# A decoder layer on one core: a re-ordered front, interleaved score stationaries, paired folds, and 128-column relative-value products

**Trace summary.** One profiled execution on the slowest core, in us unless ns is written; L12 is line 12 of the kernel. 1 busy time (PEld: TensorE's weight loads), 2 busy tenths in 40 slices (PEclk: granted clock), 3 DMA queues, 4 the chain that ended last, 5 costly groups with the idle time before them and its releaser, 6 DMA issues.

```text
span 850.3 us, 20072 instructions
## 1 busy us (share of the span) xinstructions
PE 717.5 (84%) x7718; PEld 519.4 (61%) x7718; DVE 566.9 (67%) x1537; ACT 475.4 (56%) x1283; POOL 219.0 (26%) x317
## 2 busy tenths in 40 slices
PE   4870798798997999888989999989969999999744
PEld 2540466476665666665667676775846777777534
DVE  4750596786775788767688888734655677777533
ACT  2650587686675767766677776633225555555311
POOL 2100013114024444544321312100330021122235
PEclk9995799999999999999999999999989999999968
DMA  7889844747469668995594462484326011000061
GB/s 249 291 160 167 282 108 127 222 148 216 151 197 232 195 198 253 204 312 160 161 277 154 141 199 64 109 253 155 92 109 238 13 38 38 24 32 34 30 233 41
DMA packets 111469, 134.06 MB, mean 158 GB/s; under 512 B 12732, under 2 KB 100957, under 8 KB 110736
## 3 DMA queue, kind: packets, MB, share of 16 engines
q1 hardware_dynamic: 104400, 114.41, 45.8%
q0 software_dynamic: 6976, 18.39, 8.0%
HBM read 78.11 MB, written 57.14 MB: 159 GB/s over the span
## 4 chain that ended last, share of the span: by engine, by line
PE 60%; DVE 7%; DMA 7%; ACT 6%; issue 5%; POOL 2%; SPq 0%; POOLq 0%; DVEq 0%; ACTq 0%
PE ps L1559 10%; PE ps L1758 8%; PE ps L1721 8%; PE ps L1580 8%; PE ps L1597 6%; PE ps L1548 4%; DMA bias<-rel 4%; ACT prob L903 3%; PE ps L1449 2%; PE ps L1737 2%; PE ps L1610 2%; PE ps L1695 2%; DMA xin<-slots 2%; DVE far L1122 1%; DMA rel<-rel_out 1%
## 5 line engine op out<-in xcount | busy, mean ns | idle before, releaser
L903 ACT ACTIVATE prob<-ps,low 128x1024 f32<-128x1024 f32 (+7 forms) x256 | 190.9, 756 | 24.7 <-DVE low L1126 24.2
L1559 PE MATMUL ps<-idf,prob 128*128 128x128 f32 x1152 | 176.1, 281 | 6.6 <-DVE pT L1138 3.7
L1559 PEld LDWEIGHTS ps<-idf,prob 128*128 128x128 f32 x1152 | 130.3, 143 | 34.6 <-issue 19.1
L917 ACT COPY bandT<-ps 128x384 f32<-128x384 f32 (+3 forms) x192 | 91.8, 478 | 99.1 <-PE ps L1559 97.8
L1548 PE MATMUL ps<-k,q 96*128 96x512 bf16 (+3 forms) x384 | 105.3, 332 | 19.8 <-ACT prob L903 17.5
L729 POOL TENSOR_SCALAR_AFFINE_SELECT bandT<-bandT 128x512 f32<-128x512 f32 x48 | 30.5, 636 | 342.9 <-PE ps L1580 342.9
L1126 DVE CUSTOM_DVE_ANT_0 ps<-ps,bias,far 128x384 f32<-128x384 f32 x160 | 100.1, 626 | 5.7
L1122 DVE TENSOR_REDUCE far<-ps 128x1 f32<-128x640 f32 (+4 forms) x160 | 88.3, 552 | 21.8 <-PE ps L1548 13.6
L987 ACT ACTIVATE xp<-ps,xlow 128x77 f32<-128x77 f32 x256 | 78.8, 362 | 32.6 <-DVE xlow L1267 32.6
L1138 DVE COPY pT<-ps 128x512 f32<-128x512 f32 (+3 forms) x132 | 72.3, 547 | 35.2 <-PE ps L1559 34.2
L855 ACT COPY rel_out<-ps 128x512 f32<-128x512 f32 (+1 forms) x128 | 71.9, 565 | 31.1 <-DMA rel<-rel_out 26.5
(11 more groups left out here) (160 smaller groups left out, 1073.9 us busy)
## 6 DMA issues: line engine op xcount, KB each, us to landing
bias<-rel SPq DMA_DIRECT2D x48, 768.0 KB, 6.0
rel<-rel_out SPq DMA_DIRECT2D x56, 512.0 KB, 4.2
q<-qparts POOLq DMA_DIRECT2D x78, 64.0 KB, 4.5
slots<-blank SPq DMA_DIRECT2D x1, 4112.0 KB, 14.1
rel<-border POOLq DMA_DIRECT2D x2, 2048.0 KB, 9.3
bias<-rel SPq DMA_DIRECT2D x8, 512.0 KB, 5.0
qparts<-parts SPq DMA_DIRECT2D x8, 384.0 KB, 4.0
kparts<-parts SPq DMA_DIRECT2D x8, 384.0 KB, 5.8
```

The lines of the kernel that those rows point to most:

```text
L903: nc.scalar.activation(probs_of(n, 0, (i + 1) * P), score(n), ACT.Exp, bias=low[:, h % 4:h % 4 + 1], scale=-1.0).then_inc(s_exp, 1)
L917: ins = nc.scalar.copy(to, ps[:, T_BANK + bank, (a - k0) * P:(z - k0) * P].rearrange("p (k n) -> p k n", n=P))
L1559: mm = pe.transpose(ps[:, T_BANK + bank, (kb - k0) * P:(kb - k0 + 1) * P], probs_of(n, kb * P, (kb + 1) * P), idf[:, :])
```

**Timings so far.**

| what | value |
|---|---|
| median of three runs | 852.1 us |
| the profiled execution | 852.16 us, span 850.3 us |
| PE busy | 717.5 us (84%) |
| VectorE (DVE) busy | 566.9 us (67%) |
| ScalarE (ACT) busy | 475.4 us (56%) |
| GpSimd (POOL) busy | 219.0 us (26%) |
| chain of waits, by engine | PE 60%, DVE 7%, DMA 7%, ACT 6%, issue 5% |
| ACT idle before the copies to `rel_out` (L855) | 31.1 us, 26.5 of them ended by the DMA `rel<-rel_out` |
| PE busy from 100 to 560 us (the steps) | 412.5 us of 460 |

**Reference program.**

```
Q, K, V = proj(Wq), proj(Wk), proj(Wv)                 # 16 heads of 16
scores = (Q K^T + einsum('bhqd,qkd->bhqk', Q, pek[idx])) / 4     # idx from k - q
attn   = softmax(where(causal, scores, -inf))
out    = attn V + einsum('bhqk,qkd->bhqd', attn, pev[idx])
x = x + out Wo^T
# cross-attention folded ahead: G = Wq_h K_h^T and U = V_h Wo_h for each of 16 heads
```

**Modification.** It has four parts. In the front, the third bf16 term is computed on GpSimd in place of VectorE, the order of the engines' work in a group is changed, the transfers for step 0 are issued before the stores of the last eight parts, and GpSimd's transfers of `pvt` and the second padding come after all four groups. The stacks q6, k6 and p6 hold term n at partitions n, n+6, n+12, ... in place of 16 neighbouring ones. In the fold, two units whose weights lie in the upper and the lower 64 rows are computed alternately, into two banks. Relative values take eight queries with a stationary of 128 columns in place of two products of four queries with 64 columns each; `pick` then reads 512 columns in place of 256 and `fold_values` has four products of 512 columns in place of eight of 256. `collected(st)` names unused places of x1 and v_b that replace the tile oTs.

```diff
 def load_q(eng, st):
-        eng.dma_start(q6[n * HD:(n + 1) * HD, st % 3, :, :], ...
+        eng.dma_start(q6[n:STACK:SLOTS, st % 3, :, :], ...
 def load_k(eng, part, first=0, past=len(K_SLOTS)):
-        eng.dma_start(k6[n * HD:(n + 1) * HD, :, at:at + k1 - k0], ...
+        eng.dma_start(k6[n:STACK:SLOTS, :, at:at + k1 - k0], ...
 # SP
     load_q(sp, 0)
-    store_parts(8)
     for u in (2, 3, 6, 7):
         sp.wait_ge(s_parts[u], 16)
-    load_k(sp, 0)
-    store_parts(9)
-    load_q(sp, 1)
-    store_parts(10)
+    load_k(sp, 0, 0, 3)
     write_rel(0, 0)
-    store_parts(11)
+    load_k(sp, 0, 3, 6)
     write_rel(0, 1)
-    store_parts(12)
     write_rel(0, 2)
     sp.wait_ge(s_pad[0], 32)
     read_bias(0, 0)
-    store_parts(13)
     write_rel(0, 3)
     for c in range(1, QUADS):
         read_bias(0, c)
+    load_q(sp, 1)
     load_q(sp, 2)
-    for u in range(14, 16):
+    for u in range(8, 16):
         store_parts(u)
 # GpSimd (taken off VectorE)
+def lowest(u):
+    pool.wait_ge(s_mid, u + 1)
+    nc.gpsimd.tensor_tensor(parts[:, u % PARTS, 2, :], rest[:, u % 2, :], parts[:, u % PARTS, 1, :], ALU.subtract)
 # PE, in each group of the front
-    for j in range(4): ...project...
+    project(g, 0); project(g, 1); project_values(g, 0); project(g, 2); project(g, 3)
     turn_normalised(g + 1)
-    for half_g in range(2): ...values...
+    project_values(g, 1)
 # PE, relative values, for a in range(4)
-    for e in range(2):
-        q = 8 * (4 * g + a) + 4 * e
-        pe.matmul(ps[64 * e:64 * e + 64, bank, a * 64:(a + 1) * 64],
-                  pvt[:, blk, (P - 4 - q) * HD:(P - q) * HD], bandT[:, banded(st, blk + 1), :, q:q + 4], ...)
+    q = 8 * (4 * g + a)
+    pe.matmul(ps[:, bank, a * P:(a + 1) * P],
+              pvt[:, blk, (P - 8 - q) * HD:(P - q) * HD], bandT[:, banded(st, blk + 1), :, q:q + 8], ...)
 # VectorE, pick
-    picked[:, :, 16 * g:16 * g + 16], ps[:, bank, 0:256], diag_sb
+    picked[:, :, 32 * g:32 * g + 32], ps[:, bank, :], own
 # PE, fold
-def fold_unit(n): ...one unit, its heads one after the other...
+def fold_pair(n):
+    for at in range(len(units[n][2])):
+        for n_ in (n, n + 1):
+            ...the product of head hs[at] of unit n_, rows 0:64 or 64:128 by the head's parity...
```

More of the change, by code:

```diff
@@ L26 @@
 K_SLOTS = (0, 1, 2, 0, 1, 0)
-SLOT_RUNS = ((0, 3), (3, 5), (5, 6))
-STACK = len(Q_SLOTS) * HD
+SLOTS = len(Q_SLOTS)
+STACK = SLOTS * HD
 BAND = 3 * P
@@ L99, in decoder_layer @@
         pvt = sb("pvt", [P, PV_BLOCKS, P * HD], F32, att)
-        picked = sb("picked", [P, HEADS, P // 2], F32, att)
-        oTs = sb("oTs", [P, BANK], F32, att)
+        picked = sb("picked", [P, HEADS, P], F32, att)
+        border = picked[:, 0:2, :]
         early = ExitStack()
@@ L130, in decoder_layer @@
         diag_sb = sb("diag_sb", [P, HEADS * 4], F32, att)
+        own = sb("own", [P, HEADS, 8], F32, att)
         fold_sb = sb("fold_sb", [P, 2, VW], F32, att)
@@ L150, in decoder_layer @@
         g_sb = sb("g_sb", [P, KC, BATCH, XK], F32, late)
-        sb("to_picked_end", [P, 192], F32, late)
-        sb("at_oTs", [P, BANK], F32, late)
+        sb("to_picked_end", [P, 1216], F32, late)
         oT = sb("oT", [P, 2, KC, BANK], F32, late)
@@ L410, in decoder_layer, with collected @@
             far_no.append(counted)
+        def collected(st):
+            if st <= 5:
+                return x1[:, 3:5, 0:D]
+            if st <= LAST - 2:
+                return v_b[:, TPB - 2:TPB, 0:D]
+            return x1[:, TILES - 2:TILES, 0:D]
         def merges(st, c):
@@ L460, in decoder_layer, with unit_bank @@
         CK = BATCH * NCTX
-        PER_GROUP = (XUNITS - XU) // GROUPS
-        def g_units(g):
-            return range(XU + g * PER_GROUP, XU + (g + 1) * PER_GROUP)
+        def unit_bank(n):
+            if XKV <= n < XU:
+                return (S_BANK + 2, T_BANK)[(n - XKV) // 2 % 2] + n % 2
+            return S_BANK + 2 + n % 2
         xq_w, xo_w = bias[:, 0:INNER // P, 0:D], bias[:, INNER // P:2 * INNER // P, 0:D]
@@ L489, in unit_copies @@
             what = units[n]
-            bank = ps[:, S_BANK + 2 + n % 2, :]
+            bank = ps[:, unit_bank(n), :]
             if what[0] in "kv":
@@ L525, in load_k @@
                 src = kparts.ap()[K_SLOTS[n]].rearrange("(h d) n -> d h n", d=HD)
-                eng.dma_start(k6[n * HD:(n + 1) * HD, :, at:at + k1 - k0], src[:, :, k0:k1]).then_inc(s_k[part], 16)
+                eng.dma_start(k6[n:STACK:SLOTS, :, at:at + k1 - k0], src[:, :, k0:k1]).then_inc(s_k[part], 16)
         def load_of(e):
@@ L592, in _ @@
             sp.wait_ge(s_pkd, 16)
-            for n0, n1 in SLOT_RUNS:
-                sp.dma_start(p6[n0 * HD:n1 * HD, :], pparts.ap()[0:n1 - n0].rearrange("t d j -> (t d) j")).then_inc(s_p6, 16)
+            for n, term in enumerate(K_SLOTS):
+                sp.dma_start(p6[n:STACK:SLOTS, :], pparts.ap()[term]).then_inc(s_p6, 16)
             for u in range(2, 8):
@@ L706, in pad_half @@
                                ).then_inc(s_pad[n], 16)
+            def lowest(u):
+                pool.wait_ge(s_mid, u + 1)
+                nc.gpsimd.tensor_tensor(parts[:, u % PARTS, 2, :], rest[:, u % 2, :], parts[:, u % PARTS, 1, :], ALU.subtract
+                                        ).then_inc(s_lo, 1)
             deviation(0)
@@ L711, in _ @@
             pool.dma_start(rel.ap()[0:1, P - 1:P], border[0:1, 1, 0:1]).then_inc(s_pad[0], 16)
-            deviation(1)
+            for g in range(GROUPS):
+                if g + 1 < GROUPS:
+                    deviation(g + 1)
+                for u in range(4 * g, 4 * g + 4):
+                    lowest(u)
             pool.wait_ge(s_pvd, 32)
@@ L857, in rel_copy, with copy_h @@
                                ).then_inc(s_rc, 1)
-            for g in range(GROUPS):
+            def copy_h(g):
                 act.wait_ge(s_t[1], g + 1)
@@ L864, in _ @@
                 nc.scalar.copy(hT[:, g % 2, 1, :], ps[:, T_BANK + 1, :]).then_inc(s_tc[1], 1)
+            copy_h(0)
+            for g in range(GROUPS):
                 if g == 0:
@@ L897, in _ @@
                         rel_copy(0, pair)
+                    if j == 3 and g + 1 < GROUPS:
+                        copy_h(g + 1)
             def softmax(n):
@@ L959, in _ @@
                     copy_out(LAST)
+                copy_unit(n)
+            for n in range(XU, XU + 2):
                 copy_unit(n)
@@ L973, in _ @@
                 if g < GROUPS:
-                    for n in g_units(g):
+                    for n in range(XU + 2 * (g + 1), min(XU + 2 * (g + 2), XUNITS)):
                         copy_unit(n)
+                    if g == GROUPS - 1:
+                        for n in range(XU + 2 * (g + 2), XUNITS):
+                            copy_unit(n)
             act.wait_ge(s_u, 64)
@@ L1049, in normalise @@
                 ins.then_inc(s_agg, 1)
+            def normalise(g):
                 dve.wait_ge(s_rstd, g + 1)
@@ L1057, in normalise, with copy_h @@
                 ins.then_inc(s_h, 1)
-            normalise(0)
-            for g in range(GROUPS):
+            def copy_h(g):
                 dve.wait_ge(s_t[0], g + 1)
@@ L1064, in _, with take_rest @@
                 nc.vector.tensor_copy(hT[:, g % 2, 0, :], ps[:, T_BANK, :]).then_inc(s_tc[0], 1)
[L1065 to L1071, removed]
+            def take_rest(u):
+                dve.wait_ge(s_hi, u + 1)
+                if u >= 2:
+                    dve.wait_ge(s_lo, u - 1)
+                nc.vector.tensor_tensor(rest[:, u % 2, :], full[:, u % 2, :], parts[:, u % PARTS, 0, :], ALU.subtract
+                                        ).then_inc(s_rest, 1)
@@ new lines, in take_values @@
+            def take_values(g, half_g):
+                dve.wait_ge(s_v, 2 * g + half_g + 1)
+                t = GT * g + 2 * half_g
+                v_to = v_b[:, t:t + 2, :] if t < TPB else x1[:, t:t + 2, :]
+                v_to = v_to.rearrange("p t (h d) -> p (t h) d", d=VW)
+                if t >= TPB:
+                    nc.vector.memset(v_to[:, :, HD:VW], 1.0).then_inc(s_vone, 1)
+                nc.vector.tensor_tensor(v_to[:, :, 0:HD],
+                                        ps[:, R_BANK + half_g, :].rearrange("p (a d) -> p a d", d=HD),
+                                        pev0[:, :].unsqueeze(1).broadcast_to([P, 2 * HEADS, HD]), ALU.add
+                                        ).then_inc(s_vc, 1)
@@ new lines, in _ @@
+            statistics(0)
+            normalise(0)
+            copy_h(0)
+            dve.wait_ge(s_cst, 64)
+            nc.vector.tensor_tensor(pv_in[:, :, :], pv_in[:, :, :], pev0[:, :].unsqueeze(1).broadcast_to([P, 2, HD]),
+                                    ALU.subtract).then_inc(s_pv, 1)
+            nc.vector.tensor_scalar(pk_d[:, :], pk_in[:, 1:REL + 1], pk_in[:, 0:1], None, ALU.subtract
+                                    ).then_inc(s_pk, 1)
+            for g in range(GROUPS):
+                if g + 1 < GROUPS:
```

(183 more changed lines are left out.)

29 lines of the change are left out of this document (12 added, 17 removed).

**After the run.** The kernel now needs 1.5% more time.

The changed kernel took 865.4 us (median; 862.8 to 867.1) beside 852.8 us for the kernel before (four runs now): ratio 1.0147, 95% interval 1.0114 to 1.0179. It is 12.6 us or 1.5% slower. The profiled execution's span is 865.4 us, against 850.3.

A forecast was written before the change was run, and what follows sets the result against it. The prediction took the front as bound by transfers and the steps mostly by PE. It summed 852 - 26 (front) + 22 (relative values) - 6 (fold) = 842 us, between 818 and 863.

The forecast's parts named there:

- PE idles 10% there, so part hides; I estimate that 22 us arrive.: Steps: of 37 us more on PE and 17 us more on VectorE for the relative values, 22 us reach the time.
- The rate of the products: Relative values on PE: 960 instructions of 128 columns at 0.87 ns a column take 107 us against 70.3, 37 us more.
- Why the old form was fast: Relative values on PE: 64-column instructions take 37 ns each as two array halves work at once; 128 columns can't share it.
- The rival, the pick on VectorE: Steps: `pick` reads twice the columns, 417 ns becomes about 680, 17 us more on VectorE; no chance of its own given.
- The front: Before step 0, bound by transfers: step 0 begins near 72 us instead of near 98, 26 us gained.
- The interleaved partitions: Load of k6 in the front: spread over 96 partitions, 3.1 MB at 353 GB/s takes 9 us where 119 takes 26.
- The fold: Fold on PE: pairing all row halves saves about 4 us in each of two parts, less waits for copies: 6 us.
- The other side: Whole kernel slower: k6 keeps its rate, front gives only 8 us, PE's 37 arrive nearly whole: 871 us; slower 0.26.

**Why the prediction was wrong.**

The prediction was 842 us with a range of 818 to 863; 865.4 us lies above it, on the slower side. The main cause is the new form of the relative values: with that part alone put back the kernel took 818.0 us, so the form costs 47.5 us, where the prediction charged 22. The other parts together gained 36 us (818.0 against 854.2 for the kernel before, measured beside it), where the prediction had 32. The sign of each part was right; one term was mis-sized by more than a factor of two, and it decided the sign of the sum.

**The step that failed: "PE idles 10% there, so part hides; I estimate that 22 us arrive."** The prediction added 37 us on PE and 17 on VectorE and let 22 of these 54 reach the time; 47.5 did. Of the PE part nothing hid: with the 128-column products kept and a pick of half the columns PE was busy 35.2 us longer than with the old form and the kernel took 36.4 us longer. Of the pick's part 11.0 us arrived. From the first to the last copy of a step's sums PE was idle 40.5 of 431.2 us with the old form and 44.6 of 476.2 as changed, so the idle share was no reserve that more work filled: the steps grew with the work. A reason that fits, argued and not tried: PE idles in a step mostly while it waits for VectorE or ScalarE within a head; a longer quarter on PE keeps these waiting in turn, and the same waits come again after it. The share of busy time alone can't show whether idle time can take work; what the engine waits for, and whether the added work stands before or beside that wait, does.

**The rate of the products.** The prediction took 0.87 ns a column from the context products and got 107 us for 960 products; they took 123.0 us, 128 ns each, 1.0 ns a column. So their group grew by 52.7 us, not 37. That PE in all was busy only 35.2 us longer with the narrow pick, close to the 37, is luck: other groups were about 9 us shorter, and about 9 us more of the groups' times overlapped. The weight loads of these products were busy 113.6 of those 123.0 us, 118 ns each: with only 128 columns to stream for each load of 128, the load is about as long as the product (argued from the rows; no run separates the two). The context products stream 154 columns for each load.

**Why the old form was fast: right.** The prediction said that two halves of the array work at once and that 128 columns end this. With both 64-column products sent to the same half, and the same pick, their group rose from 70.0 to 122.0 us (37 to 64 ns each) and the kernel from 818.0 to 864.7 us. The page "TensorEngine Tiling (Array Packing)" of the Trainium skill, section "When to Use Tiling", names a stationary of 64 columns as a case for 2x column tiling; the measured gain here is 122.0 / 70.0 = 1.74, so the runs agree, short of two.

**The rival, the pick on VectorE: a part.** It read 512 columns, 684 ns in place of 417, as forecast. With the pick cut back to 256 columns and the wide products kept, the kernel took 854.4 us, 11.0 us less; 36.4 us over the old form remained. The relative scores that need the bank which the pick frees waited 15.4 us for it, 8.7 with the narrow pick and 8.3 with the old form.

**The front: right at its end, given back in part.** The prediction put step 0 26 us earlier; its first scores came 26.6 us earlier (70.8 against 97.4). But step 0 then stood still for 7.45 us waiting for the queries of step 1, whose load the change puts behind all reads of the bias. With that load alone moved ahead the kernel took 857.8 us, 7.6 less. The prediction read the diff's moved stores as free and did not follow this moved load to its user. The interleaved partitions worked, though for less than the forecast, which counted 17 us for them (the load of k6 in 9 us in place of 26): with neighbouring partitions put back the DMA engines fell to 113 GB/s at full occupancy, the first scores came 11.5 us later and the kernel took 880.0 us, 14.6 more. The other 15 of the 26.6 us are the rest of the front's changes, so that the forecast of 26 met its number partly by luck.
**The fold: right.** 6 us forecast; from its first product to the first cross-attention score it took 60.3 us in place of 65.9. The two paired groups fell from 11.8 to 8.7 and from 8.8 to 5.8 us, 3 us each where the forecast had 4 less waits. No run put the pairing back alone.

**The other side, as the prediction gave it** (871 us, if the transfers stayed slow and the 37 us arrived nearly whole), had the second half right. Its first half didn't happen (the first scores came 26.6 us earlier, not 8), so 871 lies near 865.4 by luck.

**What to carry to other kernels.**

Count what the array does at once before making a product wider: two 64-column products in different halves cost 37 ns each here, one 128-column product 128 ns, so fewer and larger instructions were 1.75 times dearer for the same result. Don't let an engine that is 90% busy absorb added work in your sum because of the 10% alone; here the added busy time arrived whole. Charge it so unless a row shows a wait that the added work stands beside. When transfers are re-ordered, follow each moved one to its first user, not only the one that the order was made for.

**What the runs showed of the hardware.**

Two things stand out. Products with 128 stationary and 128 streamed columns took 128 ns, not the 112 that 0.87 ns a column gives, and 64-column products in one half took 64 ns: both 1.0 ns a column, with weight loads busy for 92 to 93% of that time (113.6 of 123.0 us, 113.2 of 122.0). And transfers into 16 neighbouring partitions held all DMA engines at full occupancy (1.07) at 113 GB/s, where they moved 274 GB/s at the same 1.07 with the partitions spread: a full busy share does not mean a full rate, and the GB/s beside it must be read too.
